# The narrow last group in twelve tiles of seven chunks

**Profiler page.** One profiled execution on the slowest core, in us unless ns is written; L12 is line 12 of the kernel. 1 busy time (PEld: TensorE's weight loads), 2 busy tenths in 40 slices (PEclk: granted clock), 3 DMA queues, 4 the chain that ended last, 5 costly groups with the idle time before them and its releaser, 6 DMA issues.

```text
span 1092.2 us, 14905 instructions
## 1 busy us (share of the span) xinstructions
PE 1083.2 (99%) x4937; PEld 901.4 (83%) x4937; DVE 960.5 (88%) x619; ACT 842.9 (77%) x831; POOL 113.9 (10%) x56
## 2 busy tenths in 40 slices
PE   9999999999999999999999999999999999999997
PEld 9888888888888888888888888888888878888886
DVE  6998898989898989898989898989898989898986
ACT  6778787878787878787878787777777777878775
POOL 4360000000000000000000000000000000000000
PEclk9999999999999999999999999999999999999999
DMA  9999999999999999999999999999999999999985
GB/s 371 412 381 412 350 422 351 421 363 423 361 423 365 423 350 422 355 422 368 422 364 422 362 422 354 422 363 421 360 421 352 397 372 420 359 414 365 417 282 172
DMA packets 74741, 417.16 MB, mean 382 GB/s; under 512 B 8608, under 2 KB 19024, under 8 KB 28256
## 3 DMA queue, kind: packets, MB, share of 16 engines
q1 hardware_dynamic: 74576, 416.75, 96.9%
q10 hardware_dynamic: 144, 0.13, 0.0%
HBM read 411.67 MB, written 5.18 MB: 382 GB/s over the span
## 4 chain that ended last, share of the span: by engine, by line
PE 44%; issue 19%; ACT 15%; DVE 12%; DMA 9%; DVEq 1%; ACTq 0%; SPq 0%
PE acc L382 14%; PE acc L376 14%; PE acc L377 14%; ACT adj_hi L438 12%; DMA adj<-adj_t 7%; DVE adj_lo L633 7%; ACT gathered L469 1%; PE h_ps L360 1%; DMA adj<-adj_narrow 1%; DMA adj<-item_t 1%; DVE adj_lo L628 1%; DVE part L664 1%; DVE items L646 1%; DVE tail_pack L626 1%; DVE items L653 1%
## 5 line engine op out<-in xcount | busy, mean ns | idle before, releaser
L633 DVE TENSOR_TENSOR adj_lo<-adj,adj_hi 128x2048 fp32r<-128x2048 f32 (+2 forms) x399 | 864.9, 2184 | 115.9 <-ACT adj_hi L438 113.4
L438 ACT CAST adj_hi<-adj 128x2048 fp32r<-128x2048 f32 (+2 forms) x399 | 721.2, 1829 | 120.1 <-DMA adj<-adj_t 107.7
L376 PE MATMUL acc<-adj_hi,h_hi 128*128 128x512 f32 (+1 forms) x1580 | 605.3, 384 | 0.8 <-ACT adj_hi L438 0.7
L377 PE MATMUL acc<-adj_hi,h_lo 128*128 128x512 f32 (+1 forms) x1580 | 604.6, 384 | 0.0
L382 PE MATMUL acc<-adj_lo,h_hi 128*128 128x512 f32 (+1 forms) x1580 | 420.1, 385 | 0.6 <-DVE adj_lo L633 0.2
L376 PEld LDWEIGHTS acc<-adj_hi,h_hi 128*128 128x128 f32 x1580 | 296.7, 188 | 60.6 <-ACT adj_hi L438 1.8
L377 PEld LDWEIGHTS acc<-adj_hi,h_lo 128*128 128x128 f32 x1580 | 296.7, 188 | 58.5
L382 PEld LDWEIGHTS acc<-adj_lo,h_hi 128*128 128x128 f32 x1580 | 292.4, 188 | 62.0 <-DVE adj_lo L633 3.9
L585 POOL TENSOR_TENSOR items<-items,minus_mean 128x512 f32<-128x512 f32 x19 | 37.4, 1967 | 595.5 <-ACT minus_mean L477 595.5
L589 POOL TENSOR_TENSOR items<-items,rstd_all 128x512 f32<-128x512 f32 x19 | 37.6, 1981 | 337.8 <-ACT rstd_all L498 337.8
L469 ACT COPY gathered<-part 32x16 f32<-32x16 f32 x152 | 30.8, 203 | 38.5 <-DVE part L659 19.4
(11 more groups left out here) (49 smaller groups left out, 165.8 us busy)
## 6 DMA issues: line engine op xcount, KB each, us to landing
adj<-adj_t SPq DMA_DIRECT2D x360, 1024.0 KB, 7.8
adj<-adj_t SPq DMA_DIRECT2D x21, 512.0 KB, 5.2
adj<-adj_narrow SPq DMA_DIRECT2D x19, 544.0 KB, 5.4
xg<-x_t SPq DMA_DIRECT2D x19, 256.0 KB, 5.6
out<-items SPq DMA_DIRECT2D x19, 256.0 KB, 2.3
adj<-item_t SPq DMA_DIRECT2D x2, 1024.0 KB, 9.3
tail_in<-adj_tail SPq DMA_DIRECT2D x57, 32.0 KB, 4.5
items<-item_t SPq DMA_DIRECT2D x4, 256.0 KB, 4.4
```

Source lines behind the costliest of these rows:

```text
L376: nc.tensor.matmul(into, h_hi[:, k, :], adj_hi[:, s, c, 0:u], start=(k == 0), stop=False)
L377: nc.tensor.matmul(into, h_lo[:, k, :], adj_hi[:, s, c, 0:u], start=False, stop=False)
L438: nc.scalar.copy(adj_hi[:, s, start:, 0:u], adj[:, a, start:, 0:u]).then_inc(hi_made, 1)
L633: nc.vector.tensor_tensor(adj_lo[:, s, start:, 0:u], adj[:, a, start:, 0:u], adj_hi[:, s, start:, 0:u].bitcast(F32), ALU.subtract).then_in ...
```

**Starting point.**

| What | Profile before |
|---|---|
| Median of the runs | 1090.81 us |
| Profiled execution: own time, span | 1093.97 us, 1092.2 us |
| PE busy | 1083.2 us (99%) |
| DVE busy | 960.5 us (88%) |
| ACT busy | 842.9 us (77%) |
| Granted clock, mean | 0.998 |
| DMA, mean over the span | 382 GB/s |
| A wide load of four chunks | 1024.0 KB, 7.8 us to landing (median) |
| A narrow load of four chunks | 544.0 KB, 5.4 us to landing (median) |

**Computes.**

```python
# x: 10000 x 128, adj: 10000 x 10000, all float32
h = item_feat @ W_item.T + b_item
b = x @ W_user.T + b_user
z = x + relu(adj @ h + b)
m = mean(z, axis=-1); v = var(z, axis=-1)
out = (z - m) / sqrt(v + 1e-5)
```

**Patch.** The narrow group's 78 chunks come in eleven tiles of seven chunks and a last one of a single chunk beside the user part, which is loaded on its own. The narrow tile lies packed in the same place: seven chunks of 272 columns side by side in the 2,048 columns that held four chunks of 512. The rings are as long as before. The steps of the epilogue that runs beside the narrow group get places of their own among its twelve tiles; those beside the wide groups stay.

```diff
--- before.py
+++ after.py
@@ -14,6 +14,7 @@
 
 
 from contextlib import ExitStack
+from dataclasses import dataclass
 
 import concourse.bass as bass
 from concourse import mybir
@@ -44,6 +45,8 @@
 TILES = (FULL + 2) // PER_TILE
 LAST = TILES - 1
 LAST_FULL = FULL - LAST * PER_TILE
+NARROW_PER_TILE = PER_TILE * WIDE // NARROW
+NARROW_TILES = (FULL + 2) // NARROW_PER_TILE + 1
 
 
 AT_USER, AT_FULL = 1, 2
@@ -71,20 +74,29 @@
 LOW_BLOCKS_FROM = 4
 
 
-RELU_AT = 4
-ADD_X_AT = 5
-TURN_AT = 6
-SUM_AT = 7
-GATHER_SUMS_AT = 8
-TOTAL_AT = 9
-SPREAD_MEAN_AT = 10
-SQUARE_AT = 12
-SUM_SQUARES_AT = 13
-GATHER_SQUARES_AT = 14
-TOTAL_SQUARES_AT = 15
-STD_AT = 15
-RSTD_AT = 16
-SPREAD_RSTD_AT = 17
+@dataclass(frozen=True)
+class EpilogueAt:
+
+    relu: int
+    add_x: int
+    turn: int
+    sums: int
+    gather_sums: int
+    total: int
+    spread_mean: int
+    square: int
+    sum_squares: int
+    gather_squares: int
+    total_squares: int
+    std: int
+    rstd: int
+    spread_rstd: int
+
+
+BESIDE_WIDE = EpilogueAt(relu=4, add_x=5, turn=6, sums=7, gather_sums=8, total=9, spread_mean=10, square=12,
+                         sum_squares=13, gather_squares=14, total_squares=15, std=15, rstd=16, spread_rstd=17)
+BESIDE_NARROW = EpilogueAt(relu=4, add_x=5, turn=5, sums=5, gather_sums=6, total=6, spread_mean=7, square=9,
+                           sum_squares=9, gather_squares=10, total_squares=10, std=11, rstd=11, spread_rstd=11)
 LOAD_X_AT = 10
 STORE_AT = 2
 
@@ -94,9 +106,44 @@
     return not isinstance(g, int) or g >= n
 
 
+def narrow(g):
+
+    return isinstance(g, int) and g == GROUPS - 1
+
+
 def width(g):
 
-    return NARROW if isinstance(g, int) and g == GROUPS - 1 else WIDE
+    return NARROW if narrow(g) else WIDE
+
+
+def tiles(g):
+
+    return NARROW_TILES if narrow(g) else TILES
+
+
+def last(g):
+
+    return tiles(g) - 1
+
+
+def tile_places(g, t):
+
+    n = NARROW_PER_TILE if narrow(g) else PER_TILE
+    return range(n) if t < last(g) else range(AT_FULL, AT_FULL + FULL - last(g) * n)
+
+
+def epilogue_at(g):
+
+    return BESIDE_NARROW if narrow(g) else BESIDE_WIDE
+
+
+def tile_of(ring, slot, g):
+
+    u = width(g)
+    if u == WIDE:
+        return ring[:, slot]
+    flat = ring[:, slot].rearrange("p c u -> p (c u)")
+    return flat[:, 0:NARROW_PER_TILE * u].rearrange("p (c u) -> p c u", u=u)
 
 
 def blocks(g):
@@ -113,7 +160,7 @@
 
     if t < 0:
         return steps_to(g - 1, TILES + t)
-    return g * STEPS + t + 2 + (1 if t == LAST else 0)
+    return g * STEPS + t + 2 + (1 if t == last(g) else 0)
 
 
 def full_chunks(t):
@@ -121,21 +168,22 @@
     return PER_TILE if t < LAST else LAST_FULL
 
 
-def chunk(t, c):
-
-    if t < LAST:
-        return t * PER_TILE + c
-    return USER if c == AT_USER else t * PER_TILE + c - AT_FULL
+def chunk(g, t, c):
+
+    n = NARROW_PER_TILE if narrow(g) else PER_TILE
+    if t < last(g):
+        return t * n + c
+    return USER if c == AT_USER else t * n + c - AT_FULL
 
 
 def parts(g, t):
 
     steps = steps_to(g, t)
-    if t == LAST:
-        return [(range(AT_USER, AT_FULL), steps - 1), (range(AT_FULL, PER_TILE), steps)]
+    if t == last(g):
+        return [(range(AT_USER, AT_FULL), steps - 1), (tile_places(g, t), steps)]
     if t == 0 and not later(g, 1):
         return [(range(*HALVES[0]), steps - 1), (range(*HALVES[1]), steps)]
-    return [(range(PER_TILE), steps)]
+    return [(tile_places(g, t), steps)]
 
 
 def gnn_kernel(nc, adj_t, adj_tail, x_t, adj_narrow, tail_narrow, x_narrow, item_t, weights, out, out_last):
@@ -277,17 +325,18 @@
                     sp.wait_ge(lo_made, steps_to(g, t - ADJ_RING))
                 elif t >= GUEST_FROM:
                     sp.wait_ge(h_product, OWN_SLOTS + (t - GUEST_FROM + 1) * PER_TILE)
-                n = full_chunks(t)
+                places = tile_places(g, t)
+                k = chunk(g, t, places[0])
                 u = width(g)
                 tail_rows = adj_tail[g] if u == WIDE else tail_narrow
                 full_rows = adj_t[g] if u == WIDE else adj_narrow
-                if t == LAST:
+                if t == last(g):
                     if not later(g, 1):
                         sp.wait_ge(tail_in_zeroed, 1)
                     for at in PACKS:
                         sp.dma_start(tail_in[at:at + TAIL, 0:u], tail_rows).then_inc(tail_landed, 16)
-                sp.dma_start(adj[:, t % ADJ_RING, PER_TILE - n:PER_TILE, 0:u],
-                             full_rows[:, t * PER_TILE:t * PER_TILE + n, :]).then_inc(adj_landed[t % ADJ_RING], 16)
+                sp.dma_start(tile_of(adj, t % ADJ_RING, g)[:, places[0]:places[-1] + 1, :],
+                             full_rows[:, k:k + len(places), :]).then_inc(adj_landed[t % ADJ_RING], 16)
 
             def load_first_half(half):
                 a, b = HALVES[half]
@@ -308,7 +357,7 @@
                     sp.dma_start(out[g], items[:, 1, :]).then_inc(out_stored, 16)
 
             def load_group(g):
-                for t in range(TILES):
+                for t in range(tiles(g)):
                     if t == STORE_AT and later(g, 2):
                         store(g - 2)
                     if t == LOAD_X_AT:
@@ -369,18 +418,19 @@
                 s = t % PART_RING
                 u = width(g)
                 into = acc[parity][:, 0:u]
+                high, low = tile_of(adj_hi, s, g), tile_of(adj_lo, s, g)
                 for places, steps in parts(g, t):
                     pe.wait_ge(hi_made, steps)
                     for c in places:
-                        k = chunk(t, c)
-                        nc.tensor.matmul(into, h_hi[:, k, :], adj_hi[:, s, c, 0:u], start=(k == 0), stop=False)
-                        nc.tensor.matmul(into, h_lo[:, k, :], adj_hi[:, s, c, 0:u], start=False, stop=False)
+                        k = chunk(g, t, c)
+                        nc.tensor.matmul(into, h_hi[:, k, :], high[:, c, :], start=(k == 0), stop=False)
+                        nc.tensor.matmul(into, h_lo[:, k, :], high[:, c, :], start=False, stop=False)
                     pe.wait_ge(lo_made, steps)
-                    if t == LAST and AT_USER in places:
+                    if t == last(g) and AT_USER in places:
                         nc.tensor.matmul(into, h_pack[:, :], tail_pack[:, 0:u], start=False, stop=False)
                     for c in places:
-                        mm = nc.tensor.matmul(into, h_hi[:, chunk(t, c), :], adj_lo[:, s, c, 0:u],
-                                              start=False, stop=(t == LAST and c == PER_TILE - 1))
+                        k = chunk(g, t, c)
+                        mm = nc.tensor.matmul(into, h_hi[:, k, :], low[:, c, :], start=False, stop=(k == FULL - 1))
                 mm.then_inc(tile_done, 1)
 
             def turn_back(g):
@@ -424,18 +474,19 @@
 
                 a, s = t % ADJ_RING, t % PART_RING
                 u = width(g)
-                start = 0
+                places = tile_places(g, t)
+                into, source = tile_of(adj_hi, s, g), tile_of(adj, a, g)
                 if later(g, 1) or t >= PART_RING:
                     act.wait_ge(tile_done, g * TILES + t - PART_RING + 1)
-                if t == LAST:
+                if t == last(g):
 
                     act.wait_ge(tail_landed, 16 * len(PACKS) * (g + 1))
                     nc.scalar.copy(tail_pack[:, 0:u], tail_in[:, 0:u])
                     act.wait_ge(x_landed, 16 * (g + 1))
-                    nc.scalar.copy(adj_hi[:, s, AT_USER, 0:u], xg[:, 0:u]).then_inc(hi_made, 1)
-                    start = AT_FULL
+                    nc.scalar.copy(into[:, AT_USER, :], xg[:, 0:u]).then_inc(hi_made, 1)
                 act.wait_ge(adj_landed[a], adj_count(g, t))
-                nc.scalar.copy(adj_hi[:, s, start:, 0:u], adj[:, a, start:, 0:u]).then_inc(hi_made, 1)
+                nc.scalar.copy(into[:, places[0]:places[-1] + 1, :],
+                               source[:, places[0]:places[-1] + 1, :]).then_inc(hi_made, 1)
 
             def split_hi_half(half):
 
@@ -453,7 +504,7 @@
                 nc.scalar.copy(h_hi[:, k:k + n, :], h_full[:, k:k + n, :]).then_inc(h_hi_made, 1)
 
             def relu(g, parity):
-                act.wait_ge(tile_done, (g + 1) * TILES)
+                act.wait_ge(tile_done, g * TILES + tiles(g))
                 if later(g, 1):
                     act.wait_ge(z_turned, g)
                 u = width(g)
@@ -512,21 +563,22 @@
                 ins.then_inc(out_ready, 1)
 
             def group(g, parity):
-                for t in range(TILES):
+                at = epilogue_at(g)
+                for t in range(tiles(g)):
                     split_hi(g, t)
-                    if t == RELU_AT:
+                    if t == at.relu:
                         relu(g - 1, 1 - parity)
-                    if t == GATHER_SUMS_AT:
+                    if t == at.gather_sums:
                         gather(2 * (g - 1) + 1)
-                    if t == SPREAD_MEAN_AT:
```

(40 more changed lines are left out.)

**Estimate beforehand.** TensorE was taken to bind: 238 narrow matmuls in 29.8 us instead of 34.6 save at most 4.8 us, less 0.6 for gaps and handovers, so 1090.8 - 4.2 = 1086.6 us, range 1085.0 to 1088.6.

**After the run.** Run time stayed within half a per cent, down by 0.3%.

The kernel with the change takes 1089.09 us, the median of 18 runs (from 1087.51 us), and the kernel before 1092.08 us, the median of 18 runs (1089.79 to 1094.02). The ratio is 0.997 with a 95% interval of 0.9962 to 0.9978: about 3.0 us are gone, between 2.4 and 4.1. One disturbed run at 1200.83 us, with a mean granted clock of 0.85 against 0.998 to 0.999 in the others, is left out of the ratio.

A forecast was written before the change was run, and what follows sets the result against it.

The forecast's parts named there:

- Where TensorE lost time: TensorE's narrow stage: 238 matmuls 0.125 us apart take 29.8 us instead of 34.6, so at most 4.8 us go.
- 0.6 us of gaps: TensorE's narrow stage: allowance of 0.6 us for gaps at the start and for coarser handovers.
- the 2.13 and 1.78 us forecast: Narrow splits of seven chunks: about 2.13 us each on VectorE and 1.78 us on ScalarE.
- TensorE is fed too slowly: Narrow loads: contiguous pieces instead of 1,088 bytes bring them near 419 GB/s, 11 MB in 26 us instead of about 32.
- a risk of the change: Epilogue beside the narrow group: compressed, it stalls VectorE and ScalarE in the last tiles; 1091 us, or 1092 if VectorE falls behind.
- the 249 GB/s: Narrow loads, third stretch: DMA engines reported busy at 0.79 but moving only 249 GB/s, against 419 for wide loads.
- The bytes in flight: Narrow loads: five tiles in flight hold 4.9 MB instead of 2.7, so the stream starts ahead.
- The size of the gain: Whole kernel: 4.2 us saved, at most 4.8 from the narrow stage with 0.6 left for gaps and handovers.
- The base: Time of the kernel before from which the gain was subtracted: 1090.8 us.
- The feared late store: Kernel's end: late store of the group before delays the last normalisation about 3 us; 1091 us, no chance of its own.

**Why the prediction was wrong.**

**The main cause of the measured gain** is the larger tile, which keeps ScalarE and VectorE far enough ahead that the epilogue of the group before, which they run beside the narrow group, no longer delays TensorE. The narrow stage here is the time from the start of TensorE's first narrow matmul to the end of its last. Before, ScalarE waits 1.5 us for VectorE's total at the deviation step of that epilogue in each of four traces, and TensorE waits 0.55 to 0.72 us for the split that comes late behind it, with waits of up to 0.28 us for splits after it. In the two longer of these traces TensorE also falls behind earlier, with 68 matmuls between 1060 and 1070 us where a full stretch has 80, while VectorE adds x, transposes and sums between its splits. With tiles of seven, ScalarE still waits 1.9, 1.3 and 1.1 us for VectorE in the epilogue, and TensorE's narrow stage of 30.1 us has no wait. With the chunks of a tile laid apart again, so that the loads came in small pieces, tiles of seven still gave 30.2 us and a ratio to the kernel before of 0.9978. With only the change's places for the epilogue's steps, in tiles of four, the stage was 35.05 us and the ratio 1.0002. With the whole change and ScalarE allowed to split only two tiles ahead of TensorE instead of four, a wait of 1.14 us came back, behind VectorE's three steps, and the ratio rose from 0.997 to 0.9991.

**Where TensorE lost time, and what would be left: right.** The prediction placed the loss in the gaps between the narrow matmuls and said that they would run 0.125 us apart, 29.8 us for 238, and 0.6 us of gaps beside that. They took 30.08 us in all, in both traces of the change, and the closing chain behind them 7.1 us in the first, where it had taken 7.0. The splits of seven chunks came out near the 2.13 and 1.78 us forecast, at 2.17 on VectorE and 1.79 on ScalarE.

**Why it lost time there: wrong.** The step that failed is "TensorE is fed too slowly" read as a matter of the loads' rate: narrow loads in pieces of 1,088 bytes, hence a low rate, hence gaps. It took the epilogue only for a risk of the change, not for what was costing time before it. The rate did rise, from 310 and 348 GB/s in the first twenty microseconds of the stage to 396 and 404. But packing alone, in tiles of four, left a stage of 33.82 us and a ratio of 0.9991 with an interval that includes 1. And with the pieces small, the loads at 349 and 361 GB/s and ScalarE waiting 5.5 us for them, tiles of seven left no gap. With the epilogue's steps asked for later in the old tiles of four, and ScalarE waiting 7.3 us for loads, the stage was 30.20 us as well (in the fastest of 12 runs), and the ratio 0.9978. One rate was also misread: the 249 GB/s from 1070 to 1080 us are no slow loading, as the DMA share there was 0.79 and the loads were ending. In that trace the DMA engines moved 324 GB/s from 1076 to 1078 us and 45 from 1078 to 1080. The loads can add to the loss when they eat up ScalarE's lead: in the four traces of the kernel before, load waits of 5.3 and 5.6 us go with stages of 34.2 and 34.6, and waits of 0.8 and 2.2 us with 31.8 and 32.3. They are not what the gain hangs on. The bytes in flight, a second reason given, come to 2.8 MB for five loads of 544 KB, not 2.7, against 4.9; the ring held as much with ScalarE allowed only two tiles ahead, when most of the gain was gone, so they alone do not bring it.

The Trainium skill, page "DMA: Bandwidth & Descriptors", section "Specifications", gives 512 bytes as the least transfer for line rate. The traces agree only in part: at DMA shares of 0.96 and more, pieces of 1,088 bytes moved 294 to 361 GB/s in the stretches of ten microseconds between 1050 and 1070 us of seven traces, and pieces of 7,616 bytes 377 to 421 in those of three, so here the rate still rises above 1,088 bytes.

**The size of the gain: too large.** The prediction took 4.2 us, from one trace in which the stage took 34.6 us. The timed gain is 3.0 us. Four traces of the kernel before show stages of 34.59, 34.24, 32.32 and 31.77 us, so the trace at hand stood at the long end. Their mean is 33.2 us, and the mean saving 3.1.

**The base: too low.** The prediction started from 1090.8 us, the median of three runs; 18 runs have 1092.08. Of the 2.5 us between the 1086.6 predicted and the 1089.09 measured, 1.3 are this and 1.2 the gain.

**The feared late store: did not come about.** The prediction's rival was that the last normalisation, which waits for the store of the group before, would start about 3 us later than it could. That store was issued at 1081.21 us, later by TensorE's clock than before (0.8 us behind its last narrow matmul, where it had been 3.5 ahead of it). Yet the last normalisation began at 1084.00 us, behind a wait for its own factors alone (0.44 us, as before).

What stays open is how the larger tile's effects share the gain: that each handover covers 2.64 us of matmuls (21 of them at 0.126 us) instead of 1.5, and that the rings hold 28 chunks instead of 16. Holding ScalarE to 14 chunks took back most of the timed gain, but left a stage of 31.88 us in its one trace. Whether the packing adds a little is open too: without it the ratio was 0.9978 (0.9967 to 0.9988), with it 0.997 (0.9962 to 0.9978).

**What to carry to other kernels.**

A low rate on busy DMA engines next to gaps on TensorE is not yet a cause: follow one of TensorE's waits back, engine by engine, and look at which other engine's wait it begins with. Where two in-order engines feed a third and also exchange results of a side job, either put each request of the side job some tiles behind what it needs, or make the tiles large enough that the feeding engines stay ahead; here each did it alone, with ratios of 0.9978 and 0.997. For an effect of 0.3%, one trace of the kernel before is not enough: the stage that lived on a small lead here took 31.8 to 34.6 us in four executions of one kernel.

**What was not expected of the hardware.**

Eleven traces, with nearly the same work ahead of the narrow stage, start it anywhere from 1048.20 to 1051.22 us. In the kernel before, a start 1 to 2 us earlier came with 3 to 5 us less of load waits and with a stage 2 to 3 us shorter, so two small differences add up to the 4 us by which its times scatter. What differs at the start is ScalarE's lead: its first narrow split began 4.8 us before the first narrow matmul in the two shorter stages, and 0.8 us before it in the two longer ones.
